# An adaptive-layernorm layer with gated delta-rule attention and experts on eight cores: the scale's load on another queue, more unread matmuls, a new order of work and a last projection in banks of its own

## The chip, the cores and the metric

The kernel runs on the 8 cores of one Trainium2 chip. Each core has its own TensorE (matmuls, "PE"), VectorE ("DVE"), ScalarE ("ACT"), GpSimd ("POOL") and SyncE ("SP", which only issues transfers here). The time is device microseconds (us) of the slowest core, median of the runs.

## The reference

There are eight sequences of 256 tokens with 256 features, one per core, so no core waits for another. One layer is computed:

```
mod = silu(c) @ wmod                    # six rows: shift, scale and gate, twice
h = layernorm(x) * (1 + scale_a) + shift_a
x = x + gate_a * delta_rule_attention(h)      # 16 key heads, 32 value heads, head size 128
h = layernorm(x) * (1 + scale_b) + shift_b
x = x + gate_b * experts(h)                   # 16 routed experts (4 per token) and a shared one
```

The attention projects h to q, k, v and z, runs a short causal convolution over q, k and v (4 taps), normalises k, runs a gated delta rule over the tokens, takes a root mean square norm of the outputs, multiplies by silu(z) and projects back with W_out.

## The kernel before

The first phase (`attention_phase`) treats two key heads (four value heads) as a *unit*; there are 8 units. The 256 tokens are two chunks of 128. In a chunk the delta rule is a triangular system, whose inverse is built by doubling the block size (`level` and `update` for blocks of 2 to 64, for two groups of four matrices); then `solve` and `residual` refine each solution twice, chunk 0 first, `state` carries the state over, `read_state` ("KS", "QS") reads it for chunk 1, and `outputs` forms the results. The steps of unit n+1 and n+2 (`project`, `turn`, `gram`) are woven in between.

The order on each engine is written out call by call: one list for TensorE, one for ScalarE, one for GpSimd, one for VectorE, in which the middle units are a loop. An engine runs its list in order and waits at each call for semaphores. PSUM banks are handed round by `BANK_ORDER`: the steps of a bank use it in that order, and a step waits until the one before it has been emptied. `FIRST_USES` and `LAST_USES` change that order at either end.

`keep_busy(times)` issues matmuls of zeros, 512 columns each, whose results nobody reads. `split_high` and `split_low` cut an fp32 weight into a high part (ScalarE) and a rest (GpSimd), so that a product is made of three passes. In the head, `modulate_first(0)` and `(1)` compute the first layernorm's shift and scale as columns, `turn_x` transposes the normalised x, ScalarE forms `hh` (the high part of h), `project_decays` and `project(0, "k", ...)` follow, and ScalarE's `last_tap(0, "k")` begins the convolution.

At the end `normalise_outputs` scales O, `turn_outputs` transposes it, `gate_outputs` multiplies by silu(z), and `project_outputs(n, c, b)` adds into `yacc`, one bank that holds the sum over all units for both chunks. `wmod_rest`, the weights of the other four rows of `mod`, is loaded into the tile `late`, which units 2 and 5 use as V and silz; `spread_gates`, `modulate`, `take_gates` and `take_modulation` compute from it. When both chunks are projected, VectorE updates x and takes the statistics of the second layernorm. Then all engines meet at a barrier, and `experts_phase` begins, which is the same in both kernels.

Of the kernel before, what the change touches and what calls it, by code (L numbers as in the profile page):

```python
# [10 lines left out]
HID, HEADS, DK, DV, VPH, TAPS = 256, 16, 128, 128, 2, 4  # L11
# [29 lines left out]
def inverse_steps(g):  # L41
# [28 lines left out]
        ("S", 7), ("Ot1", 6), ("QS", 7), ("PY0", 7), ("PY1", 7), ("Ot0", 7), ("Ot1", 7),  # L70
# [41 lines left out]
def attention_phase(nc, k, ins):  # L112
# [6 lines left out]
    with ExitStack() as ctx:  # L119
# [55 lines left out]
        xadd = On[:, 0:4, :].rearrange("p (c h) n -> p c (h n)", c=CHUNKS)  # L175
# [28 lines left out]
        assert BANK_ORDER["A0"][0] == "k" and BANK_ORDER["A1"][0] == "dec0"  # L204
        mod2 = bank("k")[:, 0:4]
# [91 lines left out]
        def _(sp):  # L297
# [59 lines left out]
        def _(pe):  # L357
# [6 lines left out]
            def modulate_first(w):  # L364
# [169 lines left out]
            def project_outputs(n, c, b):  # L534
# [47 lines left out]
            keep_busy(3, "k", 0)  # L582
# [3 lines left out]
            keep_busy(9, "q", 0)  # L586
            project(0, "q", 0)
            project(0, "q", 1)
            keep_busy(4, "res1_0", 0)
# [19 lines left out]
            start_inverse(0, 0)  # L609
            project(0, "v1", 0)  # L610
            project(0, "v1", 1)
            level(0, 2, 1)
            level(0, 2, 0)
            turn(0, "V0t")
            update(0, 2, 1)
            update(0, 2, 0)
# [6 lines left out]
            update(0, 4, 1)  # L623
            update(0, 4, 0)
            spread_decay(1, 0)
            keep_busy(1, "Y0_0", 0)
            level(0, 8, 0)
            keep_busy(2, "Y0_0", 0)
# [4 lines left out]
            level(0, 8, 1)  # L633
            turn(1, "Kt")
            keep_busy(1, "Y0_0", 0)
# [4 lines left out]
            keep_busy(2, "Y0_0", 0)  # L640
# [7 lines left out]
            spread_decay(1, 1)  # L648
            update(0, 32, 0)
            gram(1, 0)  # L650
            update(0, 32, 1)
# [5 lines left out]
            project(1, "z1", 0)  # L657
            update(0, 64, 0)
            update(0, 64, 1)
            project(1, "z1", 1)  # L660
            solve(0, 0, 0)
            start_inverse(1, 1)
            start_inverse(1, 0)
            project(1, "v1", 0)
            level(1, 2, 1)
            project(1, "v1", 1)
# [7 lines left out]
            residual(0, 2, 0)  # L674
            level(1, 4, 0)
            turn(1, "V1t")
            level(1, 4, 1)
            solve(0, 2, 0)
            project(2, "k", 1)
            spread_decay(2, 0)  # L680
            update(1, 4, 0)
            update(1, 4, 1)
            state(0)
            level(1, 8, 1)
            project(2, "q", 0)
            level(1, 8, 0)
            project(2, "q", 1)
            read_state(0, "KS")
            update(1, 8, 0)
            update(1, 8, 1)  # L690
# [3 lines left out]
            solve(0, 0, 1)  # L694
            update(1, 16, 0)
            level(1, 16, 1)
# [9 lines left out]
            update(1, 32, 0)  # L706
            solve(0, 1, 1)
            update(1, 32, 1)
            gram(2, 0)
# [10 lines left out]
            start_inverse(2, 0)  # L720
            update(1, 64, 1)
            outputs(0, 1)
# [1824 lines left out]
```

## Time and profile before

| what | value |
| --- | --- |
| median of 3 runs | 382.54 us (382.54 to 382.66) |
| the profiled execution: its own time | 381.1 us |
| the profiled execution: span of its slowest core (core 2) | 379.3 us |
| spans of the eight cores | 377.8 to 379.3 us |
| busy share of TensorE, VectorE, ScalarE, GpSimd | 94%, 76%, 69%, 56% |

The span runs from the first to the last instruction of a core; the profiled execution's own time is 1.8 us longer, and the median of the runs 1.44 us longer than that. A share of busy time is a mean over stages: TensorE's contains the unread matmuls.

### The profile page before, as it was taken

Reading aid. Unit: us, or ns where it says so; the run is one execution under the profiler, and the core shown is the slowest. Engines: PE = TensorE matmul, PEld = TensorE weight load, DVE = VectorE, ACT = ScalarE, POOL = GpSimd, SP = SyncE. Lnnn points to the kernel's source line nnn. Section 1 sums busy time; section 2 is a strip of 40 time slices with the busy share of each in tenths; the row PEclk is TensorE's granted clock in tenths of the full one; section 3 lists DMA queues with packets and bytes.
Section 4 is the critical chain, followed back from the end, with each engine's and each line's share of the span. In section 5 each row is a group of like instructions: output and inputs, shape, how many; then the busy total and the mean of one; then the engine's idle time right before and its main releaser. Section 6 shows DMA issues by size and latency. Waiting matters only on the chain. (4 is left out here: it accounts for less than half of the span.)

```text
span 379.3 us, 9271 instructions; the slowest of 8 cores (377.8 to 379.3 us)
## 1 busy us (share of the span) xinstructions
PE 357.5 (94%) x3424; PEld 314.8 (83%) x3424; DVE 290.1 (76%) x619; ACT 262.5 (69%) x702; POOL 210.7 (56%) x188
## 2 busy tenths in 40 slices
PE   6977899999999999999999999999999889999995
PEld 4555768889899989999999999998778747999894
DVE  3589978989888997897898889787333667667765
ACT  3663776897888779868877887885835144576563
POOL 0248835549636917935862895390120355799753
PEclk9799999999999999999999999999999999999999
DMA  7970320500310340070052018104610059700000
GB/s 192 307 243 3 88 84 0 167 4 4 113 58 2 83 142 3 2 225 2 0 153 75 2 53 230 33 2 136 200 39 18 0 132 286 250 1 2 0 3 28
DMA packets 9548, 31.90 MB, mean 84 GB/s; under 512 B 2016, under 2 KB 2752, under 8 KB 8352
## 3 DMA queue, kind: packets, MB, share of 16 engines
q1 hardware_dynamic: 9216, 30.79, 27.3%
q8 instruction: 28, 0.46, 0.5%
q10 hardware_dynamic: 288, 0.52, 0.4%
q14 instruction: 16, 0.13, 0.1%
HBM read 31.05 MB, written 0.26 MB: 83 GB/s over the span
## 5 line engine op out<-in xcount | busy, mean ns | idle before, releaser
L1374 POOL TENSOR_TENSOR Wl<-W,Wh 128x512 fp32r<-128x512 f32 x48 | 61.6, 1288 | 63.9 <-ACT Wh L971 50.1
L401 PE MATMUL ps<-hh,Wh 128*128 128x256 f32 x192 | 56.9, 318 | 3.2 <-DVE PT L1559 0.9
L1026 ACT ACTIVATE XZ<-ps 128x512 f16<-128x512 f32 x80 | 45.1, 601 | 12.4 <-PE ps L478 12.1
L402 PE MATMUL ps<-hh,Wl 128*128 128x256 f32 x192 | 50.0, 282 | 0.0
L1382 POOL TENSOR_TENSOR U<-Araw,ident 128x512 f16<-128x512 f32 (+1 forms) x32 | 41.3, 1299 | 14.6 <-DVE Araw L1551 13.8
L1509 DVE SCALAR_TENSOR_TENSOR rawv<-ps,W,rawv 128x255 f32<-128x255 f32 (+2 forms) x96 | 41.7, 475 | 4.7 <-ACT rawv L977 4.0
L1578 DVE TENSOR_TENSOR N<-ps,mlev 128x256 f16<-128x256 f32 x96 | 37.8, 417 | 6.9 <-PE ps L465 6.5
L401 PEld LDWEIGHTS ps<-hh,Wh 128*128 128x128 f32 x192 | 36.6, 190 | 6.8 <-issue 5.0
L406 PE MATMUL ps<-hl,Wh 128*128 128x256 f32 x192 | 38.4, 281 | 0.0
L402 PEld LDWEIGHTS ps<-hh,Wl 128*128 128x128 f32 x192 | 36.8, 192 | 0.1
L1396 POOL TENSOR_TENSOR oscale<-omean,half 128x4 f32<-128x4 f32 x16 | 17.1, 1069 | 35.4 <-ACT omean L1066 35.4
L971 ACT ACTIVATE Wh<-W 128x512 fp32r<-128x512 f32 x45 | 28.7, 637 | 9.9 <-PE ps L406 9.9
L451 PE MATMUL ps<-Y,U 128*128 128x128 f32 x256 | 35.2, 280 | 0.3 <-issue 0.2
L1034 ACT ACTIVATE Y<-ps 128x512 f32<-128x512 f32 x48 | 28.7, 598 | 8.5 <-PE ps L496 6.3
L542 PE MATMUL ps<-WO,gated 128*128 128x256 f32 x128 | 33.6, 389 | 0.8 <-DVE gated L1621 0.8
L451 PEld LDWEIGHTS ps<-Y,U 128*128 128x128 f32 x256 | 31.5, 191 | 1.5 <-issue 1.1
L406 PEld LDWEIGHTS ps<-hl,Wh 128*128 128x128 f32 x192 | 29.7, 190 | 0.0
L2131 PE MATMUL ps_ffn<-hh,Fh 128*128 128x256 f32 x96 | 26.0, 292 | 0.6 <-ACT hh L2244 0.6
L478 PE MATMUL ps<-XZ,N 128*128 128x64 f16 x384 | 26.2, 193 | 0.0
L542 PEld LDWEIGHTS ps<-WO,gated 128*128 128x128 f32 x128 | 22.3, 190 | 3.5 <-DVE gated L1621 1.5
L2132 PE MATMUL ps_ffn<-hh,Fl 128*128 128x256 f32 x96 | 25.0, 282 | 0.0
L1530 DVE TENSOR_TENSOR_SCAN E<-ps,diagb 128x512 f32<-128x512 f32 x16 | 19.5, 1221 | 6.6 <-PE ps L432 6.5
(218 smaller groups left out, 1016.3 us busy)
## 6 DMA issues: line engine op xcount, KB each, us to landing
W<-in_wh SPq DMA_DIRECT2D x7, 1552.0 KB, 8.2
F_rest<-in_fw SPq DMA_DIRECT2D x16, 384.0 KB, 11.7
WO<-in_wo SPq DMA_DIRECT2D x8, 512.0 KB, 3.8
W<-in_fw SPq DMA_DIRECT2D x8, 384.0 KB, 6.6
N<-in_ident SPq DMA_DIRECT2D x6, 256.0 KB, 10.1
W<-in_wh SPq DMA_DIRECT2D x1, 1280.0 KB, 9.3
late<-in_wmod_rest SPq DMA_DIRECT2D x1, 1024.0 KB, 8.4
esel<-in_esel SPq DMA_DIRECT2D x1, 528.0 KB, 9.3
```

The costliest lines, as they stand in the source:

```text
L401: pe.matmul(out, Wh[s][:, b, h, :], k.hh[:, h, :], start=(h == 0), stop=False)
L402: pe.matmul(out, Wl[s][:, b, h, :], k.hh[:, h, :], start=False, stop=False)
L406: last = pe.matmul(out, Wh[s][:, b, h, :], k.hl[:, h, :], start=False, stop=(h == KH - 1))
L451: last = pe.matmul(bank(step)[:, q * P:(q + 1) * P], left(q), right(q), start=True, stop=True)
L542: last = pe.matmul(yacc[:, c, :], gated[:, c, q * P:(q + 1) * P], of(WO, n)[:, b, v, :], start=False, stop=True, skip_group_check=True)
L971: act.activation(Wh[s][:], projection_weights(n, step), ACT.Copy).then_inc(high_done[s], 1)
L1026: ins = act.activation(both, bank(step).rearrange("p (w j b) -> p w j b", w=2, b=b), ACT.Copy)
L1034: empties(act.activation(Y[:, 4 * c:4 * c + 4, :].rearrange("p q n -> p (q n)"), bank(step), ACT.Copy), step)
L1374: pool.tensor_tensor(Wl[s][:], projection_weights(n, step), Wh[s][:].bitcast(fp32), ALU.subtract) \
L1382: pool.tensor_tensor(out[:, 4 * c:4 * c + 4, :], Araw[:, c].rearrange("p b v t -> p (b v) t"), k.ident[:].unsqueeze(1).broadcast_to([P, 4, ...
L1509: last = dve.scalar_tensor_tensor(out[:, b, back:T], src[:, b, 0:T - back], tap(n, step, back, b), out[:, b, back:T], ALU.mult, ALU.add)
L1578: empties(dve.tensor_tensor(half(N[b][:], b, g, 0), columns(bank(step)[:, 0:256], b), mask, ALU.mult), step)
```

## The change

1. The weights of the scale, `wmod[:, 1]`, are loaded by ScalarE's queue, behind x, and no longer by SyncE's between the identity and the first weights.
2. There are more unread matmuls in the head: one inside each `modulate_first`, 4 for 3 ahead of `project_decays`, 13 for 9 ahead of `project(0, "q")`, 7 for 4 ahead of `turn(0, "Kt")`, and some in unit 0's doubling (12 for 10 there, at other places). Around unit 7 there are fewer or others: two single ones in unit 6's solution are gone, and the last call is of 7 for 12.
3. Unit 7's projections go to two banks of their own (`y_last`). VectorE adds units 0 to 6 to x first (`add_earlier`), and unit 7's part behind it (`add_last`), chunk by chunk.
4. GpSimd no longer scales unit 7's outputs; VectorE does (`scale_last_outputs`).
5. In the bank P1 `state(6)` comes ahead of the second half of unit 5's transposed outputs, by `LAST_USES`.
6. The four lists are in another order almost everywhere, with the same calls otherwise; `take_gates` stands ahead of `right_sides(7)` instead of behind the first half of unit 7's gated outputs, and `spread_gates(0, 0)` ahead of `level(7, 64, 1)`.

```diff
 LAST_USES = {
     "P1": [
-        ("S", 7), ("Ot1", 6), ("QS", 7), ("PY0", 7), ("PY1", 7), ("Ot0", 7), ("Ot1", 7),
+        ("S", 6), ("Ot1", 5), ("QS", 6), ("PY0", 6), ("PY1", 6), ("Ot0", 6), ("S", 7), ("Ot1", 6), ("QS", 7),
+        ("PY0", 7), ("PY1", 7), ("Ot0", 7), ("Ot1", 7),
...
-        xadd = On[:, 0:4, :].rearrange("p (c h) n -> p c (h n)", c=CHUNKS)
+        xadd = E[:, 0].rearrange("p c b t -> p c (b t)")
...
+        y_last = [bank(f"Xt{c}")[:, 0:HID] for c in range(CHUNKS)]
...
-            for w in (0, 1):
-                sp.dma_start(wmod[:, w], ins["wmod"][w]).then_inc(wmod_in[w], 16)
-                if w == 0:
-                    sp.dma_start(k.ident[:], ins["ident"]).then_inc(ident_in, 16)
+            sp.dma_start(wmod[:, 0], ins["wmod"][0]).then_inc(wmod_in[0], 16)
+            sp.dma_start(k.ident[:], ins["ident"]).then_inc(ident_in, 16)
...
+                    if f == 0:
+                        keep_busy(1)
...
+                if n == UNITS - 1 and b == 0:
+                    wait_free(pe, f"Xt{c}", UNITS)
...
-                    last = pe.matmul(yacc[:, c, :], gated[:, c, q * P:(q + 1) * P], of(WO, n)[:, b, v, :],
-                                     start=False, stop=True, skip_group_check=True)
+                    last = pe.matmul(yacc[:, c, :] if n < UNITS - 1 else y_last[c], gated[:, c, q * P:(q + 1) * P],
+                                     of(WO, n)[:, b, v, :], start=(n == UNITS - 1 and q == 0),
+                                     stop=True, skip_group_check=True)
...
             act.dma_start(k.x[:], ins["x"]).then_inc(x_in, 16)
+            act.dma_start(wmod[:, 1], ins["wmod"][1]).then_inc(wmod_in[1], 16)
...
+                if n == UNITS - 1:
+                    return
...
+            def scale_last_outputs(c):
+                wait_filled(dve, f"Ot{c}", UNITS - 2)
+                dve.wait_ge(o_scaled[c], UNITS)
+                dve.tensor_tensor(On[:, 4 * c:4 * c + 4, :], O[:, 4 * c:4 * c + 4, :],
+                                  oscale[:, 4 * c:4 * c + 4].unsqueeze(2).broadcast_to([P, 4, P]),
+                                  ALU.mult).then_inc(o_normed[c], 1)
+
+            def add_earlier(c):
+                dve.wait_ge(gate_step, 5)
+                for other in range(CHUNKS):
+                    dve.wait_ge(projected[other], UNITS - 1)
+                dve.tensor_tensor(xadd[:, c, :], yacc[:, c, :], k.gates[:, 0, :], ALU.mult).then_inc(x_step, 1)
+                dve.wait_ge(x_step, 2 * c + 1)
+                dve.tensor_tensor(k.x[:, c, :], k.x[:, c, :], xadd[:, c, :], ALU.add).then_inc(x_step, 1)
+
+            def add_last(c):
+                dve.wait_ge(projected[c], UNITS)
+                dve.wait_ge(x_step, 2 * CHUNKS)
+                dve.tensor_tensor(xadd[:, c, :], y_last[c], k.gates[:, 0, :], ALU.mult).then_inc(x_step, 1)
+                dve.wait_ge(x_step, 2 * CHUNKS + 2 * c + 1)
+                dve.tensor_tensor(k.x[:, c, :], k.x[:, c, :], xadd[:, c, :], ALU.add).then_inc(x_step, 1)
+                dve.wait_ge(x_step, 2 * CHUNKS + 2 * c + 2)
+                dve.bn_stats(k.stats2[:, c, :], k.x[:, c, :]).then_inc(k.stats2_done, 1)
```

The orders, one instruction or run of equal ones per row, with the line, the operation and out<-in; the names are tiles of the kernel, `ps` is PSUM. TensorE from the start, before (`zeros` marks an unread matmul, L371 is `modulate_first`, L380 `turn_x`, L388 `project_decays`):

```order
L361 MATMUL ps<-zeros 128x512 x10
L371 MATMUL ps<-scT,On 128x1 x8
L380 MATMUL ps<-ident,DQS 128x128 x4
L361 MATMUL ps<-zeros 128x512 x3
L388 MATMUL ps<-hT,wab 64x256 x2
```
and with the change:

```order
L361 MATMUL ps<-zeros 128x512 x10
L371 MATMUL ps<-scT,On 128x1 x2
L361 MATMUL ps<-zeros 128x512
L371 MATMUL ps<-scT,On 128x1 x4
L361 MATMUL ps<-zeros 128x512
L371 MATMUL ps<-scT,On 128x1 x2
L382 MATMUL ps<-ident,DQS 128x128 x4
L361 MATMUL ps<-zeros 128x512 x4
L390 MATMUL ps<-hT,wab 64x256 x2
```
An unread matmul stands inside each of the two modulations, and one more follows `turn_x`.

VectorE from unit 7's decayed solution (EY) on, before (R is `right_sides`, gates and diagb are `take_gates`):

```order
L1585 TENSOR_TENSOR RB<-V,ps 128x512
L1592 TENSOR_TENSOR EY<-ps,edge 128x512
L1602 SCALAR_TENSOR_TENSOR R<-ps,tokw,V 128x128 x4
L1621 SCALAR_TENSOR_TENSOR gated<-ps,nw,silz 128x512
L1585 TENSOR_TENSOR RB<-R,ps 128x512 x2
L1612 TENSOR_TENSOR O<-ps,DQS 128x512
L1621 SCALAR_TENSOR_TENSOR gated<-ps,nw,silz 128x512
L1700 COPY gates<-ps 128x512
L1702 SCALAR_TENSOR_TENSOR diagb<-gates 128x512
L1703 TENSOR_SCALAR diagb<-gates 128x512
L1705 TENSOR_SCALAR diagb<-diagb 128x512
L1707 SCALAR_TENSOR_TENSOR gates<-diagb 128x512
```
and with the change:

```order
L1619 TENSOR_TENSOR O<-ps,DQS 128x512
L1592 TENSOR_TENSOR RB<-V,ps 128x512
L1652 SCALAR_TENSOR_TENSOR gated<-ps,nw,silz 128x512
L1599 TENSOR_TENSOR EY<-ps,edge 128x512
L1731 COPY gates<-ps 128x512
L1733 SCALAR_TENSOR_TENSOR diagb<-gates 128x512
L1734 TENSOR_SCALAR diagb<-gates 128x512
L1736 TENSOR_SCALAR diagb<-diagb 128x512
L1738 SCALAR_TENSOR_TENSOR gates<-diagb 128x512
L1609 SCALAR_TENSOR_TENSOR R<-ps,tokw,V 128x128 x4
L1652 SCALAR_TENSOR_TENSOR gated<-ps,nw,silz 128x512
L1592 TENSOR_TENSOR RB<-R,ps 128x512 x2
```
The five instructions of `take_gates` now stand between EY and R, and unit 6's first gated output ahead of EY.

TensorE at the end of the first phase, before (L542 is `project_outputs`, two rows' worth for each call; L531 `turn_outputs`; L561 `modulate`):

```order
L531 MATMUL ps<-ident,On 128x128 x4
L561 MATMUL ps<-scT,late 128x1
L542 MATMUL ps<-WO,gated 128x256 x6
L561 MATMUL ps<-scT,late 128x1
L531 MATMUL ps<-ident,On 128x128 x4
L361 MATMUL ps<-zeros 128x512 x3
L542 MATMUL ps<-WO,gated 128x256 x4
L361 MATMUL ps<-zeros 128x512 x12
```
and with the change (L546, L533, L566):

```order
L533 MATMUL ps<-ident,On 128x128 x4
L546 MATMUL ps<-WO,gated 128x256 x2
L566 MATMUL ps<-scT,late 128x1
L546 MATMUL ps<-WO,gated 128x256 x2
L361 MATMUL ps<-zeros 128x512
L533 MATMUL ps<-ident,On 128x128 x4
L546 MATMUL ps<-WO,gated 128x256 x2
L361 MATMUL ps<-zeros 128x512 x3
L546 MATMUL ps<-WO,gated 128x256 x4
L361 MATMUL ps<-zeros 128x512 x7
```
The second half of chunk 0's projection now follows the transposes of chunk 1, and 7 unread matmuls end the phase.

## Rows read from the trace of the kernel before

**Rows 1.** the page's DMA issues: KB each, us from issue to landing.
```profile
late<-in_wmod_rest SPq DMA_DIRECT2D x1, 1024.0 KB, 8.4
```

**Rows 2.** core 2, 126 to 158 us: us busy (instructions) of each engine, clock, DMA.
```profile
126.00:158.00 32.00, 32.00 (x353) 30.07 (x352) 27.37 (x59) 26.15 (x74) 20.38 (x18) 1.00 0.23 68
```

**Rows 3.** timeline of core 2, first 24 us: start, duration, engine, line, operation [idle before <- releaser].
```profile
7.75 1.87 PE L371 MATMUL ps<-scT,On 128*128 128x1 f32 x8 [2.06 <-DMA On<-in_wmod]
...
9.12 0.20 ACT L1115 ACTIVATE rate<-alog 32x1 f32<-32x1 f32 x1 [4.66 <-DMA alog<-in_alog]
...
10.27 0.56 ACT L1123 ACTIVATE hh<-ps,modT 128x256 fp32r<-128x256 f32 x1 [0.43 <-PE ps L380]
...
15.76 0.84 ACT L977 ACTIVATE rawk<-ps,W 128x256 f32<-128x256 f32 x2 [0.20 <-PE ps L406]
...
18.50 0.39 PE L401 MATMUL ps<-hh,Wh 128*128 128x256 f32 x1 [0.83 <-POOL Wl L1374]
```

**Rows 4.** the same of core 5, and its first instruction behind the barrier.
```profile
9.89 1.16 ACT L1123 ACTIVATE hh<-ps,modT 128x256 fp32r<-128x256 f32 x2
...
14.41 0.84 ACT L977 ACTIVATE rawk<-ps,W 128x256 f32<-128x256 f32 x2
...
305.44 2.10 PE L2168 MATMUL ps_ffn<-N,ident 128*128 128x512 f16 x9 [0.47 <-PEq L119]
```

**Rows 5.** two windows of core 2: the last figures are granted clock, DMA share, GB/s.
```profile
6.00:8.00 2.00, 0.25 (x2) 0.25 (x2) 0.42 (x3) 0.00 (x0) 0.00 (x0) 0.91 1.06 283
...
14.00:15.00 1.00, 1.00 (x8) 1.00 (x8) 0.47 (x1) 0.94 (x3) 0.00 (x0) 0.77 1.14 358
```

**Rows 6.** timeline of core 2, unit 0: ScalarE at 27 us.
```profile
27.03 0.60 ACT L1008 ACTIVATE silz<-ps 128x512 f32<-128x512 f32 x1 [0.30 <-PE ps L406]
27.52 0.62 ACT L971 ACTIVATE Wh<-W 128x512 fp32r<-128x512 f32 x1
```

**Rows 7.** timeline of core 2, one unit of the loop: the way from Kt to Kback.
```profile
140.75 0.60 PE L420 MATMUL ps<-ident,rawk 128*128 128x128 f32 x4
...
144.56 0.69 DVE L1522 TENSOR_TENSOR Ktok<-ps,kscale 128x512 f32<-128x512 f32 x1 [1.12 <-POOL kscale L1379]
...
146.54 0.60 PE L420 MATMUL ps<-ident,Ktok 128*128 128x128 f32 x4
```

**Rows 8.** timeline of core 2, unit 7: the late weights and what stands around them.
```profile
260.89 1.10 PE L509 MATMUL ps<-EY,Ktok 128*128 128x256 f32 x4 [0.29 <-DVE gated L1621]
...
271.95 0.58 PE L561 MATMUL ps<-scT,late 128*128 128x1 f32 x4
```

**Rows 9.** timeline of core 2, SyncE's queue at 260 us.
```profile
260.86 0.35 SPq L336 DMA_DIRECT2D late<-in_wmod_rest  x1
```

**Rows 10.** timeline of core 2, 284 to 302 us: VectorE and GpSimd before the last gate.
```profile
284.75 1.13 DVE L1602 SCALAR_TENSOR_TENSOR R<-ps,tokw,V 128x128 f32<-128x128 f32 x4 [3.04 <-PE ps L517]
...
297.13 0.68 DVE L1700 COPY gates<-ps 128x512 f32<-128x512 f32 x1
...
298.43 1.04 POOL L1401 TENSOR_TENSOR On<-O,oscale 128x512 f32<-128x512 f32 x1
298.46 1.29 DVE L1703 TENSOR_SCALAR diagb<-gates 128x512 f32<-128x512 f32 x1
...
299.79 0.43 DVE L1705 TENSOR_SCALAR diagb<-diagb 128x512 f32<-128x512 f32 x1
```

**Rows 11.** timeline of core 2, 300 to 307 us: the end of the first phase.
```profile
300.86 0.74 DVE L1621 SCALAR_TENSOR_TENSOR gated<-ps,nw,silz 128x512 f32<-128x512 f32 x1
...
301.66 1.99 PE L542 MATMUL ps<-WO,gated 128*128 128x256 f32 x8 [0.83 <-DVE gated L1621]
303.49 2.75 PE L361 MATMUL ps<-zeros 128*128 128x512 f16 x12
303.79 0.42 DVE L1998 TENSOR_TENSOR On<-ps,gates 128x256 f32<-128x256 f32 x1 [2.05 <-PE ps L542]
...
306.71 2.10 PE L2168 MATMUL ps_ffn<-N,ident 128*128 128x512 f16 x9 [0.47 <-PEq L119]
```

More of the change, by code:

```diff
@@ L746, in _ @@
             project_outputs(0, 0, 0)
+            level(2, 8, 0)
+            update(2, 4, 1)
             state(1)
             level(2, 8, 1)
-            level(2, 8, 0)
             project(3, "q", 0)
@@ L823, in _ @@
             project(7, "q", 1)
+            update(6, 8, 1)
             level(6, 16, 0)
+            read_state(5, "QS")
+            turn(7, "Kt")
+            project_outputs(4, 1, 0)
             project_outputs(4, 0, 1)
-            update(6, 8, 1)
-            read_state(5, "QS")
             solve(5, 0, 1)
-            turn(7, "Kt")
             update(6, 16, 0)
             level(6, 16, 1)
-            residual(5, 1, 1)
             project(7, "z0", 0)
@@ L864, in _ @@
             solve(6, 1, 0)
-            project(7, "v1", 1)
-            update(7, 2, 0)
-            residual(6, 2, 0)
-            turn_outputs(5, 0)
-            update(7, 2, 1)
-            project_outputs(4, 1, 0)
+            turn_outputs(5, 0)
+            update(7, 2, 0)
+            update(7, 2, 1)
+            residual(6, 2, 0)
+            level(7, 4, 0)
+            project(7, "v1", 1)
             level(7, 4, 1)
-            level(7, 4, 0)
             solve(6, 2, 0)
-            turn_outputs(5, 1)
-            project_outputs(4, 1, 1)
+            update(7, 4, 0)
             update(7, 4, 1)
-            update(7, 4, 0)
             keep_busy(1, "V0t", 7)
@@ L880, in _ @@
             level(7, 8, 0)
-            turn(7, "V0t")
-            level(7, 8, 1)
-            read_state(6, "KS")
-            update(7, 8, 0)
-            update(7, 8, 1)
-            read_state(6, "QS")
-            turn(7, "V1t")
+            level(7, 8, 1)
+            project_outputs(4, 1, 1)
+            turn_outputs(5, 1)
+            read_state(6, "KS")
+            update(7, 8, 1)
+            update(7, 8, 0)
+            read_state(6, "QS")
+            turn(7, "V0t")
             level(7, 16, 1)
@@ L915, in _ @@
             solve(7, 1, 0)
+            spread_gates(0, 1)
+            spread_gates(1, 0)
+            residual(7, 2, 0)
             turn_outputs(6, 0)
-            keep_busy(1, "res2_0", 7)
-            residual(7, 2, 0)
+            spread_gates(1, 1)
+            solve(7, 2, 0)
             project_outputs(5, 1, 0)
-            solve(7, 2, 0)
+            state(7)
             project_outputs(5, 1, 1)
-            state(7)
+            read_state(7, "KS")
+            modulate(0, 0)
+            modulate(0, 1)
             modulate(1, 0)
-            keep_busy(2, "KS", 7)
-            read_state(7, "KS")
-            spread_gates(0, 0)
             turn_outputs(6, 1)
-            modulate(1, 1)
-            spread_gates(0, 1)
-            modulate(2, 0)
-            modulate(2, 1)
+            keep_busy(3, "Y0_1", 7)
             solve(7, 0, 1)
@@ L1823, in _ @@
             convolve(2, "v0", 3)
+            take_residual(1, 1, 0)
             level(2, 2, 0)
-            take_residual(1, 1, 0)
+            level(2, 2, 1)
             convolve(2, "v1", 1)
-            level(2, 2, 1)
             convolve(2, "v1", 2)
@@ L1847, in _ @@
             convolve(3, "q", 3)
+            level(2, 16, 1)
             floor_keys(3)
-            level(2, 32, 1)
             normalise_keys(3)
             take_residual(1, 1, 1)
+            level(2, 32, 1)
+            scan(3, 1)
             level(2, 32, 0)
-            scan(3, 1)
             key_products(3, 0)
@@ L1978, in _ @@
             level(7, 64, 0)
+            take_residual(7, 1, 0)
             second_outputs(6)
-            take_residual(7, 1, 0)
+            take_residual(7, 2, 0)
             gate_outputs(6, 0)
-            take_residual(7, 2, 0)
             decay_solution(7)
+            take_gates()
             right_sides(7)
```

498 lines of the change are left out of this document (247 added, 251 removed).

## The prediction, made before the changed kernel had run

> **What bounds the kernel now.** I read the windows first, then the list of waits of TensorE, then the timelines of the three stretches in which TensorE does wait. From about 62 to 260 us TensorE is busy without a gap, while VectorE, ScalarE and GpSimd have room [rows 2]; in the list of waits TensorE has next to none there. The work of TensorE in that stretch is the same in both kernels, so its length moves only if the new order makes TensorE wait. Ahead of it lies a head that is bound by latency: transfers, the first layernorm, the first projections. Behind it lies the end of unit 7, a chain of small steps from engine to engine, and a barrier after which everything is as before. A microsecond won in the head is not lost again: core 5 starts unit 0's key convolution 1.35 us ahead of core 2 (14.41 against 15.76) and comes out of the barrier 1.27 us ahead of it (305.44 against 306.71) [rows 3, 4, 11]. So the head and the end are added up, and the middle is a risk.
>
> **The head.** TensorE waits 2.06 us for the scale's weights before the second modulation [rows 3]. The new queue should bring them sooner, since they no longer stand behind the identity. But this wait isn't the one that ends last. ScalarE takes alog's exponential when alog has landed, at 9.12 us, casts the first weights, and only then makes hh at 10.27; of that it waited 0.43 us for the transposed x [rows 3]. On core 5 ScalarE found x ready and made hh at 9.89 [rows 4]. So an earlier scale is worth at most 0.43 us on core 2 if alog lands as before. Nothing of the same bytes has gone, so I take it that alog does. The bounds are 0 (the load comes no sooner) and 0.9 us (alog, one issue further up in SyncE's queue, lands about half a microsecond sooner too).
>
> The second part of the head is the clock. Core 2's granted clock falls to its lower level within the window of 6 to 8 us (mean 0.91), when TensorE had nothing to do but wait for the scale, and is back within that of 14 to 15 us (mean 0.77) [rows 5]. From hh to the first tap core 2 needs 5.49 us and core 5, whose clock came back earlier, 4.52 us [rows 3, 4]. With one unread matmul in each modulation, the second modulation sooner, and a fourth behind the transposes, TensorE's idle stretch there is cut up. If the clock stayed up for all of it, I estimate 1.5 us from those rows (0.97 us and about half as much again, since core 5 had part of it at the low level). But hh can't start before about 9.8 us, the transposes will be over by 8, and four unread matmuls of 0.23 us each (2.75 for 12) [rows 11] fill only 0.9 us of what is then a new gap. So I count on a part only: 0.6 us on the slowest core, bounds 0 and 1.5. Head: 0.4 + 0.6 = 1.0 us, from 0 to 2.4.
>
> The other unread matmuls lie under waits: 4 more ahead of q are 0.9 us, and TensorE waited 0.83 us there for GpSimd's rest of the weights [rows 3]; 3 more ahead of Kt are 0.7 us, in front of a wait for VectorE of twice that. They cost nothing, as long as the chain beside them doesn't get shorter than they are; then they cost the difference, a few tenths.
>
> **Unit 0.** The cast of z1's weights is moved between the decays and the silu's table on ScalarE. It takes 0.62 us, and ScalarE had 0.30 us to spare before silu [rows 6]. Silu empties the bank in which the decays are spread, and these feed the scan, so about 0.3 us come onto the chain; the bounds are 0 and 0.6. In the doubling there are 12 unread matmuls for 10, 0.5 us more, of which most cover waits: 0.15 us, bounds 0 and 0.5. Sum: +0.45 us.
>
> **The loop.** Kback needs the normalised keys, which are there 4.50 us after Kt began (140.75 to 144.56 + 0.69); TensorE came to Kback 5.79 us after it, 1.29 us to spare [rows 7]. In the new list there stand between them one `solve`, one `project_outputs`, two `update`, one `level`, one `residual` and the two halves of z0. With the lengths which these have in the same timeline (0.2, 0.95, 0.24 each, 0.12, 0.95, 1.5; a `project_outputs` is half of the 1.99 us of [rows 11]) and Kt's own 0.44 this is 4.6 us. So the room shrinks from 1.3 to 0.1 us. That still holds, and I put the loop at 0; bounds −0.3 and +2.
>
> **Unit 7.** `state(6)` waits 0.29 us for a gated output of unit 5, whose bank it shares [rows 8]; with the new bank order it doesn't. Two single unread matmuls, 0.23 us each, are gone in a stretch without idle time. Together −0.75 us. Against it: `late` is free once that gated output is made, SyncE issues its load at 260.86, it takes 8.4 us, so the weights are there at 269.3, and the first matmul that reads them is issued at 271.95 [rows 1, 8, 9]. Now the transposes and the gating stand behind `state(6)`, `level(7, 8)` and a projection. I count 1.3 us later for the load, so 270.6, while TensorE comes to `spread_gates(0, 0)` more than a microsecond sooner, at about 270.5: a stall of 0.1 to 1.5 us, taken as 0.3, on the chain, since `level(7, 64, 1)` is behind it in TensorE's list. At EY, unit 6's first gated output (0.74 us) now comes first, for another 0.25 us. Sum: −0.2 us, from −1.2 to +1.2.
>
> **`take_gates`** now stands between EY and R. VectorE had 3.04 us idle there, and the five instructions took 3.7 us, from 297.13 to the gated output at 300.86 [rows 10, 11]. But one of them took 1.29 us while GpSimd scaled O beside it, and the next, of the same shape, 0.43 us when GpSimd was through [rows 10]. Without GpSimd at work the five take 2.9 us, which fits into 3.04; with it, R is 0.7 us late. I take 0. The Trainium skill ("SBUF — State Buffer", on the port that VectorE and GpSimd share) says that a VectorE operation in a two-port mode and a GpSimd operation exclude each other for a whole instruction; the trace agrees (1.29 against 0.43 us).
>
> **The end.** Unit 7's second half is scaled by VectorE, about 0.7 us for GpSimd's 1.04 [rows 10], and the last gated output no longer waits for `take_gates`: it can start at 299.9 for 300.86 [rows 11]. But TensorE has other work by then: the transposes end at 299.9, the projection of chunk 0 follows (0.95), then three unread matmuls (0.7), so the last projection starts at 301.5 for 301.66 and ends at 303.5. Here VectorE decides: `add_earlier` has four instructions of 0.45 us apart and fits between the gated output and 302.5, `add_last(0)` takes three more to 303.8, and `add_last(1)` ends at 305.15, where the six instructions from 303.79 on ended at 306.38. That is −1.2 us; bounds −0.9 and −1.6. The barrier follows the later of this and the 7 unread matmuls (1.6 us from 303.5, so 305.1).
>
> **Sum.** −1.0 + 0.45 + 0 − 0.2 + 0 − 1.2 = −1.95 us on the profiled execution, from 381.1 to 379.15. This execution is 1.44 us below the median of the runs, so the same difference gives 382.54 − 1.95 = 380.6 us.
>
> **The rivals.** A measurement of this kernel can tell about 0.2% (0.77 us) from no change.
>
> *The clock stays up through the whole head.* Then the head gives 2.4 for 1.0: 379.2 us. For it: the cut-up gap. Against it: ScalarE's own chain, which leaves TensorE idle from 8.5 us to about 10.8.
>
> *The scale comes no sooner.* The Trainium skill ("DMA: Bandwidth & Descriptors", on issuing engines not being separate queues) says that loads issued from two engines run on the same 16 DMA engines and interleave, and that a second one saves only issue time. As a mechanism here: the DMA engines are at a share of 1.06 from 6 to 8 us [rows 5], so x, shift, scale and keys share a full pipe, and a scale that moves ahead pushes the shift or the keys back. Then the 0.4 us go, and the clock's 0.6 with them: 381.6 us, 0.25% below the median.
>
> *No change that can be told.* Unit 0's two items at their upper ends (1.1 for 0.45) and the late load at 1.2 us for 0.3 take 1.55 us back: 382.1 us.
>
> *Slower.* Kback comes too early for the keys in the loop. In the new order of VectorE `take_residual` (0.69 us) stands ahead of the normalisation, and only 0.1 us of room is left [rows 7]. Each of the five units 3 to 7 would then wait. With 0.65 us in each, 3.25 us are lost: 380.6 + 3.25 = 383.85 us. The kernel is slower than before from a wait of 0.4 us in each unit on (5 x 0.4 = 2.0), and by more than can be told from 0.55 on. For it: the room. Against it: the residual is issued 1.95 us after Kt and its result taken by 3.7, before the scale of the keys is there at 3.8.
>
> **How the numbers follow.** Chances: the forecast with 0.8 to 3 us won 0.55; clock up throughout or otherwise more than 3 us 0.12; scale no sooner 0.10 (half of it within 0.2%); no change 0.12; slower 0.11. So faster 0.72, same 0.17, slower 0.11. The predicted time is the forecast's, 380.6. The range reaches from 378.9 (the clock's case, 379.2, and the end at its bound) to 382.6 (all but the slower case).
>
> **What would show it.** Right: the first tap on ScalarE at 14.4 to 15.2 us on the slowest core; the second modulation ahead of 7 us; the windows of the loop without idle TensorE; `spread_gates(0, 0)` within 0.5 us of the matmul ahead of it; the middle instruction of `take_gates` at 0.43 us; from the last gated output to the barrier's end 5.5 us for 5.85 before, with that output 1.0 us sooner behind EY. Wrong: waits of TensorE on Ktok in the loop, R more than 0.5 us behind its matmul, the low clock until 15 us on any core.

## The result, and the profile after

| what | value |
| --- | --- |
| median after | 383.38 us (12 runs) |
| median before, on the same chip | 382.54 us (12 runs) |
| ratio | 1.0024, 95% interval 1.0013 to 1.0035 |
| the profiled execution after: own time, span of its slowest core (core 2) | 383.0 us, 381.2 us |
| spans of the eight cores after | 377.6 to 381.2 us |
| busy share of TensorE, VectorE, ScalarE, GpSimd | 94%, 79%, 69%, 55% |

One of the 12 runs after took 405.8 us, with one die's four cores at a lower granted clock, and the ratio leaves it out.

By the ratio the kernel became 0.9 us slower; 380.6 us was forecast, 1.95 us faster. Of the two profiles' slowest cores, both core 2, the span grew by 1.9 us.

The best ruler is VectorE's second `scan` of each unit. Between two of them a stretch has the same length on all eight cores to 0.06 us, before and after (one core of the kernel before, core 1, took 25.47 us in unit 0's stretch for 25.36 to 25.39 on the others), so a change of a few tenths can be seen; only the way to unit 0's and from unit 7's on differ from core to core. Two such stretches of core 2, first of the kernel before and then after, as windows (busy time of each engine with its instructions, granted clock, DMA share, GB/s):

```profile
147.47:179.69 32.22, 32.22 (x357) 30.29 (x354) 27.53 (x59) 26.13 (x74) 19.84 (x18) 1.00 0.22 67
```

```profile
182.45:215.23 32.78, 32.49 (x354) 30.14 (x353) 29.09 (x61) 26.39 (x74) 20.01 (x18) 1.00 0.20 66
```

A unit of the loop costs 0.56 us more. TensorE now has idle time, and VectorE is 1.56 us busier with the same work: from scan to scan both kernels have 59 of its instructions (the windows touch two more after). Core 2's way from start to end, in us. The last four columns are experiments of the next section: the kernel before with the new order in its first third, middle or end alone, and the kernel after with one wait more ("held"). "Unit 3's stretch" means the one from unit 3's scan to unit 4's:

| stretch | before | after | first third | middle | end | held |
| --- | --- | --- | --- | --- | --- | --- |
| to unit 0's second scan | 30.11 | 31.36 | 28.40 | 28.91 | 27.78 | 30.94 |
| to unit 1's | 25.36 | 24.90 | 24.88 | 25.38 | 25.36 | 24.88 |
| to unit 2's | 27.82 | 29.39 | 29.40 | 27.83 | 27.82 | 28.49 |
| to unit 3's | 31.95 | 31.42 | 31.64 | 31.79 | 31.94 | 32.65 |
| to unit 4's | 32.23 | 32.54 | 32.23 | 32.55 | 32.23 | 32.55 |
| to unit 5's | 32.22 | 32.84 | 32.23 | 32.77 | 32.23 | 32.14 |
| to unit 6's | 32.23 | 32.78 | 32.24 | 32.77 | 32.24 | 32.15 |
| to unit 7's | 30.67 | 32.45 | 30.68 | 36.57 | 32.28 | 32.16 |
| to the barrier | 64.12 | 60.53 | 64.13 | 64.13 | 60.02 | 60.00 |
| behind the barrier | 72.59 | 72.99 | 72.57 | 72.40 | 72.40 | 72.44 |

So after minus before on core 2 is +1.25 in the head, −0.46 in unit 0, +1.04 in units 1 and 2, +1.48 in units 3 to 5, −1.81 from unit 6's scan to the barrier and +0.40 behind it: 1.90 us.

**The head after**, timeline of core 2 (start, duration, engine, line, operation [idle before <- releaser]), against [rows 3]:

```profile
7.16 0.58 PE L371 MATMUL ps<-scT,On 128*128 128x1 f32 x4 [1.97 <-DMA On<-in_wmod]
...
8.91 0.20 ACT L1120 ACTIVATE rate<-alog 32x1 f32<-32x1 f32 x1 [3.71 <-DMA alog<-in_alog]
...
9.38 0.85 PE L371 MATMUL ps<-scT,On 128*128 128x1 f32 x4
10.09 1.09 PE L382 MATMUL ps<-ident,DQS 128*128 128x128 f32 x4
10.89 0.56 ACT L1128 ACTIVATE hh<-ps,modT 128x256 fp32r<-128x256 f32 x1 [1.25 <-PE ps L382]
...
16.62 0.84 ACT L981 ACTIVATE rawk<-ps,W 128x256 f32<-128x256 f32 x2
```

It is now the shift's weights for which TensorE waits, until 7.16 us, where it had them at 4.74 before. The scale no longer makes it wait, but both modulations come behind that later start, and ScalarE waits 1.25 us for the transposes where it waited 0.43.

**The loop after.** The profile of core 2 about VectorE's two first levels (XZ<-U,m), GpSimd's cuts and TensorE's `start_inverse`, first before, then after:

```profile
152.39 1.28 POOL L1382 TENSOR_TENSOR U<-Araw,ident 128x512 f16<-128x512 f32 x1
152.91 1.39 DVE L1568 TENSOR_TENSOR XZ<-U,m 128x512 f16<-128x512 f16 x2
155.61 0.61 PE L451 MATMUL ps<-ident,XZ 128*128 128x128 f16 x8
```

```profile
154.98 2.71 POOL L1379 TENSOR_TENSOR Wl<-W,Wh 128x512 fp32r<-128x512 f32 x2
155.05 2.92 DVE L1575 TENSOR_TENSOR XZ<-U,m 128x512 f16<-128x512 f16 x2 [0.21 <-POOL U L1387]
158.03 0.62 PE L453 MATMUL ps<-ident,XZ 128*128 128x128 f16 x8 [0.26 <-DVE XZ L1575]
```

U is the rounded system, XZ what VectorE's first level makes of it, and Wl<-W,Wh is GpSimd's cut (`split_low`). Before, GpSimd is through with the rounded system soon after VectorE begins, and TensorE comes 1.3 us after the pair. After, GpSimd cuts the weights of v1 and of the next k all through the pair, the pair takes 2.92 us for 1.39, and TensorE waits. Before, too, the pair wasn't free of this: its first half took 1.05 us beside the end of U and its second 0.41.

**The end after**, core 2, against [rows 8 to 11]; the first read of the late weights, the middle instruction of `take_gates`, R, the last gated output and the barrier's end:

```profile
274.70 0.70 PE L577 MATMUL ps<-late,scT 128*128 128x256 f32 x2 [0.35 <-DMA late<-in_wmod_rest]
...
285.98 0.41 DVE L1734 TENSOR_SCALAR diagb<-gates 128x512 f32<-128x512 f32 x1
...
287.76 1.13 DVE L1609 SCALAR_TENSOR_TENSOR R<-ps,tokw,V 128x128 f32<-128x128 f32 x4 [0.18 <-PE ps L519]
...
302.85 0.75 DVE L1652 SCALAR_TENSOR_TENSOR gated<-ps,nw,silz 128x512 f32<-128x512 f32 x1 [0.75 <-PE ps L533]
...
308.21 1.02 PE L2195 MATMUL ps_ffn<-N,ident 128*128 128x512 f16 x4 [0.65 <-PEq L120]
```

### The profile page after: what moved, and what is told of

It is laid out like the page before. It is cut to its first block and busy times, and to the rows that moved or that the text cites. A ratio compares the mean times of both kernels' runs of the same rounds, so it can differ in the third digit from the quotient of the medians.

```text
span 381.2 us, 9292 instructions; the slowest of 8 cores (377.6 to 381.2 us)
## 1 busy us (share of the span) xinstructions
PE 360.0 (94%) x3431; PEld 315.5 (83%) x3431; DVE 299.7 (79%) x625; ACT 263.3 (69%) x702; POOL 209.5 (55%) x186
## 5 line engine op out<-in xcount | busy, mean ns | idle before, releaser
L1379 POOL TENSOR_TENSOR Wl<-W,Wh 128x512 fp32r<-128x512 f32 x48 | 62.4, 1310 | 64.1 <-ACT Wh L975 49.8
L1030 ACT ACTIVATE XZ<-ps 128x512 f16<-128x512 f32 x80 | 47.1, 600 | 19.7 <-PE ps L480 19.2
L403 PE MATMUL ps<-hh,Wh 128*128 128x256 f32 x192 | 56.1, 314 | 2.2 <-DVE PT L1566 1.1
L975 ACT ACTIVATE Wh<-W 128x512 fp32r<-128x512 f32 x45 | 27.8, 635 | 9.7 <-PE ps L408 9.7
L546 PE MATMUL ps<-WO,gated 128*128 128x256 f32 x128 | 33.4, 386 | 0.0
L467 PE MATMUL ps<-XZ,U 128*128 128x64 f16 x384 | 24.4, 193 | 0.6 <-ACT XZ L1030 0.5
L361 PE MATMUL ps<-zeros 128*128 128x512 f16 x77 | 23.5, 424 | 1.0 <-DVE zeros L1741 1.0
```

The lines of the kernel that those rows point to most:

```text
L403: pe.matmul(out, Wh[s][:, b, h, :], k.hh[:, h, :], start=(h == 0), stop=False)
L546: last = pe.matmul(yacc[:, c, :] if n < UNITS - 1 else y_last[c], gated[:, c, q * P:(q + 1) * P], of(WO, n)[:, b, v, :], start=(n == UNITS ...
L1030: ins = act.activation(both, bank(step).rearrange("p (w j b) -> p w j b", w=2, b=b), ACT.Copy)
L1379: pool.tensor_tensor(Wl[s][:], projection_weights(n, step), Wh[s][:].bitcast(fp32), ALU.subtract) \
```

## The experiments

The theory: the loss of the middle comes from GpSimd working beside VectorE's first levels, which the two lists' new order brings together; the loss of the head comes from the scale's new queue. The rivals: TensorE's own new order costs the loop its time; the unread matmuls cost the head its time; the clock behind the barrier falls because only 7 unread matmuls bridge it.

**One part at a time.** The lists of the two kernels can be cut at places where both have done the same calls, and put together anew; a third of the list is then a part of its own. Each ratio below is the time over that of the kernel before on the same chip, with its 95% interval. The first run has the old lists and only the new queue:

```diff
+            act.dma_start(wmod[:, 1], ins["wmod"][1]).then_inc(wmod_in[1], 16)
```

> The kernel before with one change: the scale's weights are loaded by ScalarE's queue behind x. If the new queue holds back the shift's weights and c (in the profile after the first modulation began at 7.16 us on core 2, for 4.74 before), the first tap of unit 0 comes later on the slowest core and the whole takes 0.3 to 1.0 us more than before. If the late head of core 2 came from the unread matmuls or from chance in the transfers, this kernel takes as long as before within 0.3 us, or 0.4 us less.

Measured: 1.0018 (1.0009 to 1.0028), 0.7 us slower. In the profile TensorE begins the modulations at 5.70 to 6.88 us on the eight cores, for 4.74 to 6.40 before, and needs no second start for the scale (core 2):

```profile
6.79 2.89 PE L369 MATMUL ps<-scT,On 128*128 128x1 f32 x16 [1.95 <-DMA On<-in_wmod]
10.33 0.56 ACT L1122 ACTIVATE hh<-ps,modT 128x256 fp32r<-128x256 f32 x1 [0.68 <-PE ps L378]
```

Both modulations in one go end no sooner than two with a wait between them did. The scale's load takes its time from the shift's: this is the rival of the prediction in which the scale comes no sooner. Where the 0.7 us go, the profile doesn't show. The last core ends its modulations 0.7 us later (10.3 us for 9.6), but unit 0's second scan comes at 29.02 to 30.20 us for 28.76 to 30.11, and the profiled execution was the fastest of its kernel.

**The first third alone.** The queue stays as it was.

> The kernel before with the new order and the new unread matmuls of all four engines from the start to unit 3's keys, and the old order behind; the scale's load stays where it was. If the order of units 0 to 2 costs time (in the profile after GpSimd works beside VectorE's first level of unit 1, which takes 2.91 us for 1.4, and TensorE waits 0.57 and 0.71 us there), it is 0.8 to 1.6 us slower. If the loss lies in the transfers and in the loop, it is as fast as before or up to 0.6 us faster by the clock in the head.

Measured: 1.0036 (1.0024 to 1.0049), 1.4 us slower. Unit 0's stretch is 0.48 us shorter, but those of units 1 and 2 together 1.27 us longer than before (table); the rest is the way to unit 0's second scan, 28.40 to 30.89 us on the eight cores for 28.76 to 30.11. Of that way the last part, from ScalarE's first tap to the scan, takes 14.72 to 14.76 us for 14.35 to 14.37 before, on every core. So this order loses time by itself, whatever the queue does.

**The middle alone.** It is the new order from unit 3's queries to unit 7's keys.

> The kernel before with the new order of all four engines from unit 3's queries to unit 7's keys alone, four units long. If the order of the loop costs what the two profiles differ by (32.8 for 32.2 us in each of the later units), it is 1.0 to 2.4 us slower, and VectorE's pair of first levels takes 2.9 us for 1.4. If the loss came into the loop from ahead of it (a head that leaves the engines in another phase), it is as fast as before within 0.3 us.

Measured: 1.0203 (1.0190 to 1.0217), 7.8 us slower. The stretches from unit 3's scan to unit 6's are those of the kernel after to 0.07 us, on top of a head that is that of before: the loss is in the order of the loop, and doesn't come into it from ahead. Most of the 7.8 us is the seam, though. Where the new middle meets the old end, GpSimd scales an output late (core 2), and unit 6's stretch takes 36.57 us:

```profile
233.43 0.66 PE L531 MATMUL ps<-ident,On 128*128 128x128 f32 x4 [3.60 <-POOL On L1725]
```

**The end alone.** With the new order of unit 7 come the banks of its last projection and the scaling by VectorE.

> The kernel before with the new end alone: order of unit 7 and behind on all four engines, the last projection in banks of its own, VectorE scaling unit 7's outputs, 7 unread matmuls for 12. If the end gained what the two profiles show on core 2 (1.8 us from unit 7's scan to the barrier), it is 1.4 to 1.9 us faster than before. If part of the gain was only catching up from the later arrival, or is lost again behind the barrier by a lower clock (0.4 us on core 2), it is 0.9 to 1.4 us faster.

Measured: 0.9939 (0.9926 to 0.9953), 2.3 us faster, more than any theory gave. From unit 6's scan to the barrier it is 92.30 us for 94.79 and 92.98 after.

**Is it GpSimd beside VectorE?** One wait is added to the kernel after, and in another run one call is moved in the kernel before.

```diff
+                if step == "v1" and n:
+                    for c in range(CHUNKS):
+                        pool.wait_ge(z_ready[c], n + 1)
                 low_part(n, step)
```

> The kernel after, in which GpSimd waits in units 1 to 7 until VectorE has made both first levels, before it cuts v1's weights; so it no longer works beside them. If the shared access of the two engines makes the pair 2.9 us long and TensorE wait for it, the pair comes back to 1.0 to 1.4 us, TensorE's wait for XZ in the loop goes, and a late unit takes 32.5 us for 32.78; unit 2's stretch is 0.5 to 1.2 us shorter than its 29.38. If the pair is slow for another reason, it stays above 2.5 us. A wait of TensorE for v1's low part may take some of it back.

Measured: 0.9984 (0.9975 to 0.9993) of before, where the kernel after stood at 1.0024: some 1.5 us won by a wait. The pair, core 2:

```profile
154.95 0.76 DVE L1927 TENSOR_TENSOR XZ<-U,m 128x512 f16<-128x512 f16 x2 [0.21 <-POOL U L1714]
155.79 2.51 POOL L1706 TENSOR_TENSOR Wl<-W,Wh 128x512 fp32r<-128x512 f32 x2 [0.88 <-DVE XZ L1927]
157.50 0.61 PE L453 MATMUL ps<-ident,XZ 128*128 128x128 f16 x8
```

The pair takes 0.76 us alone and took 2.92 beside two cuts, which take 1.28 us each alone, so each first level lost about 1.1 us; the cuts themselves lost 0.2 us in all (2.71 for 2.51). A late unit comes from 32.78 to 32.14 us: the 0.55 us that the new order had lost are back, and 0.09 us more is won. These 0.64 us are more than the 0.3 us of waits which the profile names. TensorE's busy time in the unit fell from 32.49 to 32.15 us with 354 records in both, so the profile had counted the rest of the wait as busy:

```profile
181.65:213.80 32.15, 32.15 (x354) 30.06 (x353) 27.32 (x61) 26.26 (x74) 19.69 (x18) 1.00 0.21 68
```

TensorE's own order, the rival, costs nothing in these units. In unit 2 the hold made a new wait (32.65 us for 31.42), for GpSimd's scaled output, core 2:

```profile
97.55 0.66 PE L533 MATMUL ps<-ident,On 128*128 128x128 f32 x4 [1.18 <-POOL On L1735]
```

The move in the kernel before, in GpSimd's loop:

```diff
                 rounded(i - 2, 0)
+                rounded(i - 2, 1)
                 split_low(i - 2, "v1")
-                rounded(i - 2, 1)
```

> The kernel before with one call moved in GpSimd's list, in units 3 to 6: the second half of the rounded system right behind the first, ahead of v1's cut, as in the kernel after. If this place is what costs the loop its time, GpSimd's cuts fall beside VectorE's first levels, the pair takes 2.5 us or more for 1.4 and a unit 32.4 to 32.8 us for 32.23. If the other orders (TensorE's above all) cost it, the unit stays at 32.23 us.

Measured: 1.0027 (1.0017 to 1.0038), 1.0 us slower, but not in the loop. Its units stay at 32.23 us, although the pair is longer:

```profile
152.48 2.10 DVE L1917 TENSOR_TENSOR XZ<-U,m 128x512 f16<-128x512 f16 x2
152.82 1.47 POOL L1698 TENSOR_TENSOR Wl<-W,Wh 128x512 fp32r<-128x512 f32 x1
155.19 0.61 PE L451 MATMUL ps<-ident,XZ 128*128 128x128 f16 x8
```

The pair ended 0.6 us ahead of TensorE's next matmuls on it: the order of the kernel before had room for the contention, that of after has none. What it cost lies in unit 6's stretch (31.71 for 30.67 us). So it takes both, the contention and a pair without room, and the place of this one call explains only a part.

**The head and the end.** In the next kernel the numbers of unread matmuls ahead of unit 0's projections are the new ones, and one stands in each modulation; all else is as before.

```diff
-            keep_busy(9, "q", 0)
+            keep_busy(13, "q", 0)
```

> The kernel before with the new numbers of unread matmuls in the head alone: one inside each modulation, 4 for 3, 13 for 9 and 7 for 4. If these lie under waits, as the prediction had it, it is as fast as before or up to 0.6 us faster by the clock. If, on cores whose clock is at its lower level there, they take more time than the waits they fill (in the profiles with the new numbers unit 0's second scan came at 30.9 to 31.4 us on the slowest core, with the old ones at 29.9 to 30.5), it is 0.5 to 1.0 us slower than before.

Measured: 0.9996 (0.9983 to 1.0009), no difference that can be told. The loss that I expected here is not there; the gain of 0.6 us that the prediction counted by the clock would lie at the very edge of the interval. The first tap comes at 13.11 to 16.27 us on the eight cores, a wider spread than before (14.41 to 15.76). Before, the three unread matmuls ahead of `project_decays` took 0.49 to 0.50 us each on all eight cores, which is half rate (0.23 at the full one). The four of this kernel took 0.48 us each on six cores, 0.40 and 0.26 on the other two. So the new matmuls hold the clock up on few cores, and not on the slowest, which counts.

**The late load and the rest of the end.** In the first of these runs one call of TensorE's list moves:

> The kernel before with the new end, and the first read of the late weights moved behind unit 7's last update in TensorE's list. If the late load is what makes the stretch from unit 7's scan to the barrier differ from core to core (59.92 to 60.67 us with the new end alone), it is 60.0 us or less on every core and the kernel 0.3 us faster than with the new end alone, 0.7% faster than before. If the differences come from the clock, they stay, and it is 0.6% faster than before.

```diff
-            spread_gates(0, 0)
             level(7, 64, 1)
...
             update(7, 64, 0)
+            spread_gates(0, 0)
```

Measured: 0.9940 (0.9926 to 0.9954), as the new end alone. The stretch from unit 7's scan to the barrier is 60.34 to 60.39 us on seven cores and 60.98 on one, where the end alone had 59.92 to 60.67: the spread is smaller, as it would be if the late load made it, but the place itself costs 0.4 us on the cores that don't wait. In the profile of the end alone the cores that waited 0.24 to 0.51 us for the late weights are those with 60.37 to 60.67 us, and no core's granted clock fell there.

> The same, and also the new order and the new unread matmuls of all engines from the start through unit 0, with the old order from unit 1 to unit 6 and the scale's load where it was. In the profile of the new first third unit 0's stretch was 0.49 us shorter (24.88 for 25.37). If that is a gain of its own, this kernel is 0.8 to 0.9% faster than before (3.1 to 3.4 us). If it was only work put off into the next unit (29.38 for 27.82 us there), the next stretch is longer by as much and the kernel is 0.7% faster or less.

Measured: 0.9959 (0.9946 to 0.9972), worse than without the new unit 0, though the intervals touch. Unit 0's stretch is 24.87 us for 25.36, the next 28.34 for 27.82: the gain was work put off into unit 1. The loss lies ahead of both: on the last core unit 0's second scan comes at 31.07 us, for 29.91 in the run before this one, and 0.37 us of that is the same longer way from the first tap to the scan as in the first third alone.

> The kernel before with the new end, and with GpSimd held back from v1's cut in unit 7 until VectorE has made that unit's first levels. If the shared access also costs the end its time (from unit 7's scan to the barrier 59.95 us or more in the kernel after, 59.17 at best when GpSimd was held; unit 7's scan 32.17 for 32.45 us behind unit 6's), this kernel is 0.5 to 0.9 us faster than with the new end alone, that is 0.75 to 0.85% faster than before. If it gains only where the loop is tight, it is as fast as the new end alone, 0.6% faster than before.

Measured: 0.9933 (0.9918 to 0.9947), by the ratio 0.2 us better than the end alone, which the intervals don't tell apart. From unit 7's scan to the barrier it is 59.16 to 60.20 us, 0.75 us less at best than the end alone (59.92), but cores 4 to 7 then took 74.2 us behind the barrier for 72.4.

> The kernel after with three things mended: GpSimd held back as in the run with held cuts (0.9984 of before), the scale's load back on SyncE's queue, and the old numbers of unread matmuls ahead of unit 0's projections and none inside the modulations. If queue and unread matmuls are the two losses of the head, each of 0.2%, it stands at 0.994 to 0.996 of before. If the head's loss was chance in the transfers, it stays at 0.998.

Measured: 0.9955 (0.9942 to 0.9968), 1.1 us better than with the hold alone (0.9984). The queue alone had cost 0.7 us and the unread matmuls alone nothing that can be told, so the head's loss was not chance. Which of the two mended things gave how much, this run can't tell.

> The mended kernel (the kernel after with GpSimd held back, the scale's load on SyncE's queue and the old unread matmuls in the head), but without the hold in unit 2. There the hold itself made TensorE wait 1.18 us for GpSimd's scaled outputs, and the stretch from unit 2's second scan to unit 3's was 32.67 us for 31.42 in the kernel after. If that wait is all that the hold costs, this stretch comes back to 31.4 us, the later units stay at 32.14 us, and the kernel is 0.8 to 0.95% faster than before, the fastest of all. If the hold in unit 2 also paid by VectorE's first levels, the stretch comes back only half way, to 32 us, and it is 0.6 to 0.7% faster.

Measured: 378.19 us against 381.21, 0.9922 (0.9908 to 0.9935): 3.0 us faster than before, and the lowest ratio of all, though the intervals don't tell it from the end held back or the end alone. The stretch to unit 3's scan is back at 31.42 us, in full. Its slowest core is one that waited for the late weights (core 5; the windows begin behind the wait):

```profile
271.44 0.70 PE L577 MATMUL ps<-late,scT 128*128 128x256 f32 x2 [1.66 <-DMA late<-in_wmod_rest]
```

```profile
272.00:274.00 2.00, 1.78 (x23) 1.40 (x22) 0.76 (x2) 1.26 (x3) 0.00 (x0) 0.79 0.59 200
274.00:276.00 2.00, 2.00 (x10) 1.54 (x9) 0.00 (x0) 0.18 (x1) 0.00 (x0) 0.50 0.04 15
276.00:278.00 2.00, 2.00 (x17) 2.00 (x17) 0.00 (x0) 1.78 (x10) 0.11 (x1) 0.86 0.03 8
```

## Why the prediction was wrong, step by step

**What bounds the kernel.** That the middle can only lengthen if the new order makes TensorE wait was right, and the row that I read there, TensorE busy throughout [rows 2], was true. The step that failed is the term of the loop, put at 0 with a bound of +2, and with it how I looked for such a wait: I checked one chain, the keys on their way to Kback [rows 7]. Core 2 measured +2.52 us from unit 1's scan to unit 6's. The wait was on XZ, and the runs with the hold showed its cause: it takes the units of the loop from 32.78 to 32.14 us, and with it in unit 1 alone of the first two, units 1 and 2 take 59.90 us (28.48 + 31.42) for 60.81 after and 59.77 before. With it also in units 3 to 5 the whole stretch takes 156.7 us, for 159.0 after and 156.5 before: 2.2 of the 2.5 us are back. The named rival, keys too late in the loop, did not come: TensorE never waited for Ktok there. That rival had the mechanism wrong, and that its sign came true was luck.

**The contention was in the prediction, at one place only.** I read from [rows 10] that a VectorE instruction took 1.29 us beside GpSimd and 0.43 alone, and applied it to `take_gates`, where the forecast of 0 held (0.41 us for the middle instruction; EY to R 3.73 us, as before). I should have asked the same of every VectorE instruction that the new order puts beside GpSimd. The Trainium skill ("SBUF — State Buffer", section "SBUF: two separate sides") names a second kind that takes the shared port, a VectorE operation with two SBUF inputs against a GpSimd operation that reads SBUF, and says that the loser is blocked for the whole instruction. The first levels are of this kind: U and m lie in SBUF, and so do the W and Wh that the cut reads. The trace agrees: 2.92 us for 0.76, beside two cuts that take 1.28 us each alone.

**The head, forecast −1.0 us, measured +1.25 on the slowest core.** Of the 1.25 us 0.62 lie ahead of hh (10.89 us for 10.27), 0.24 between hh and the first tap (5.73 us for 5.49) and 0.39 between the tap and unit 0's second scan (14.74 us for 14.35). The last part isn't of the head's terms: it is the same to 0.04 us on all eight cores in every kernel with the new order of unit 0 (14.72 to 14.76 us) and absent in every one with the old (14.35 to 14.40). The prediction had it under unit 0, as the 0.3 us of ScalarE's cast ahead of silu, and its size was right; that the cast alone makes it, no run shows. Both terms of the head failed. The 0.4 us for a sooner scale: alog came about as before (8.91 for 9.12), but the shift came 2.4 us later on core 2, which I had called a rival at 0.10. The run with the queue alone showed the same later start, and was 0.7 us slower. I had the full pipe in view [rows 5] and asked of it only whether alog would land later, and not the load that is needed first. The Trainium skill ("DMA: Bandwidth & Descriptors", section "Issuing engines are not separate DMA queues") says that such loads interleave on the same DMA engines, whichever engine started them. The trace agrees (modulations from 5.70 to 6.88 us for 4.74 to 6.40). The 0.6 us for the clock: the unread matmuls alone measured 0.9996. Core 2 was still at the lower level from 14 to 15 us, which I had named as the sign of a miss (window of core 2 after, with the clock third from the end):

```profile
14.00:15.00 1.00, 1.00 (x3) 0.28 (x2) 0.00 (x0) 0.17 (x1) 0.00 (x0) 0.50 1.19 411
```

The mean of the eight cores' second scans of unit 0 moved by only +0.09 us (29.68 to 29.77), and that of their first taps by −0.28 (15.31 to 15.03): in the mean the head was a little faster, but the slowest counts, and its scan moved by 1.25.

**Unit 0, forecast +0.45 us.** 0.3 us of these lie ahead of its second scan and are counted above. For its stretch that leaves +0.15, and −0.46 was measured, but this was work put off into unit 1, whose stretch and the next took 1.04 us more. In the kernel with the new unit 0 and the new end the two stretches cancel (−0.49 and +0.52). I priced items of unit 0 and never looked where the work went, or what stood beside it in the next unit.

**Unit 7, forecast −0.2 us**: from unit 6's scan to R −0.30 us. The stall on the late weights was 0.35 us on core 2 where 0.3 was taken, within 0.1 to 1.5, and 0.85 us on core 5. But the size was met by luck, by errors that cancel. On the cores that didn't wait for the late weights R comes 71.94 to 72.00 us behind unit 6's scan after, 72.83 to 72.96 before, and 70.89 to 70.91 with the hold. So without the contention the new order wins 1.9 to 2.1 us, where I had counted 0.5 (0.75 less the 0.25 at EY). The contention takes 1.0 of it back, and the stall of 0.35 us costs core 2 another 0.6 (72.53).

**The end, forecast −1.2 us, measured −1.5**: R to the last gated output 15.09 us for 16.11, where −0.96 was forecast; from there to the barrier's end 5.36 for 5.85, where 5.5 was forecast. It fits the mechanism: `take_gates` out of the way, GpSimd's scaling gone, x updated in two steps. No run takes these three apart.

**The sum.** The terms add up as they stand; only the range's lower end, 379.2 us less the 0.4 of the end's bound, is 378.8 and not 378.9. The parts measured alone: +0.7 for the queue, +1.4 for the first third, +1.5 for the loop (by the stretches of units 3 to 5, without the seam), −2.3 for the end and +0.2 in unit 6's stretch (32.45 for 32.28) make +1.5 us; +0.9 was measured (0.5 to 1.3), and each of the ratios is itself uncertain by 0.4 to 0.5 us, so they account for it within that. Two things stay open: the 0.3 us that unit 3's stretch keeps in every kernel with the new middle, held or not (32.54 for 32.23), and the spread of the head over the cores, which I can't give to a single instruction, and with it what the 0.7 us of the queue are made of.

## What to carry to other kernels

A list's new order is to be checked for which VectorE and GpSimd instructions now run side by side, not only for the distance between a producer and its reader; a wait that keeps them apart can be a gain of its own. A load that moves to another queue can take its share of the pipe from what is needed first, as the shift's weights show here, so ask for the first wait, not for the one removed. On eight cores a latency-bound head is a distribution, and what counts is its last core.

## What was not expected of the hardware

**A short wait can cost twice.** In the fastest kernel core 0 waited 1.12 us for the late weights and kept its clock; core 5 waited 1.66 us, and its granted clock then stood at 0.50 for the window of 274 to 276 us. From unit 7's scan to the barrier they took 60.52 and 62.70 us, core 2 without a wait 59.18: so the longer wait came with 3.5 us, about twice itself, and the shorter with 1.3 us. On core 6 a wait of 0.82 us came with 1.0 us. What made core 5's clock fall, no run isolates.

**The clock behind the barrier** fell on some cores in some executions, after core 1:

```profile
325.00:330.00 5.00, 5.00 (x41) 4.96 (x40) 1.75 (x5) 3.26 (x8) 3.98 (x4) 0.83 0.34 116
330.00:335.00 5.00, 5.00 (x39) 4.93 (x39) 3.08 (x6) 3.85 (x9) 4.05 (x4) 0.82 0.00 0
```

TensorE was busy throughout, and the phase took 74.3 us for 72.4. It came too with the old twelve unread matmuls ahead of the barrier (the kernel with unread matmuls alone, 74.16 us on core 4) and stayed away with the new seven (the end alone, 72.4 to 72.5 on all cores). So their number alone doesn't bring it, and that rival falls; what does stays open.

**A granted clock of 1.00 isn't always one.** After, core 7 shows 1.00 in the window of 11 to 13 us, yet its four unread matmuls took 1.91 us, 0.48 each, where twelve took 2.75, 0.23 each, at the end of the phase before [rows 11]:

```profile
11.42 1.91 PE L361 MATMUL ps<-zeros 128*128 128x512 f16 x4
```

```profile
11.00:13.00 2.00, 2.00 (x7) 0.82 (x6) 1.09 (x3) 1.13 (x2) 0.69 (x1) 1.00 0.81 223
```

In the kernel with unread matmuls alone cores 0 and 6 both show 1.00 from 8 to 12 us, and their four took 1.91 and 1.03 us. The duration of a matmul of known size is the better witness.
